# Attention: separate places and separate loads of an input tile for the transposes and for the residual sum

## What was changed

The eight places of the input tiles become four places `XI` for the statistics and transposes and four places `XR` for the residual sum, and each tile of `x_in` is loaded into both. A load into `XI` waits for the normalisation of the tile four before; a load into `XR` waits for the store of the tile four before. In the loop SyncE issues the `XI` load of tile n+9 at the head of step n, then waits for the sum of tile n, stores it, and loads tile n+3 into `XR`, which first waits for the store of tile n-1. GpSimd waits for the `XR` load ahead of each sum. A wait of ScalarE for one store ahead of the first gate product becomes a wait of SyncE for all stores at the end of its attention part.

```diff
--- before.py
+++ after.py
@@ -109,8 +109,11 @@
         def PT0(n):
             return kb(136 + 4 * (n % 2))
 
+        def XI(t):
+            return f32(144 + 4 * (t % 4))
+
         def XR(t):
-            return f32(144 + 4 * (t % 8))
+            return f32(160 + 4 * (t % 4))
 
         def XS0(u):
             return kb(176 + 2 * (u % 2))
@@ -160,7 +163,7 @@
         def source(u):
 
             if u < 32:
-                return XR(u)
+                return XI(u)
             if u < 40:
                 return f32(96 + 4 * (u % 4))
             return XP((u - 40) % 8)
@@ -174,7 +177,8 @@
             + ["xadd", "radd", "c_gam", "c_bet", "c_add", "t_w2k"]
             + ["consts", "wv_in", "wq_in", "wk_in", "cast_gu0", "cast_gu1", "cast_w", "gb_in", "tx_in",
                "tres_st", "cw_in"]
-            + ["x_in%d" % i for i in range(8)] + ["xa_st%d" % i for i in range(8)]
+            + ["x_in%d" % i for i in range(4)] + ["xr_in%d" % i for i in range(4)]
+            + ["xa_st%d" % i for i in range(4)]
             + ["xf_in%d" % i for i in range(4)] + ["gu_in%d" % i for i in range(4)]
             + ["wd_in%d" % i for i in range(4)] + ["xp_in%d" % i for i in range(3)]
             + ["rx_in%d" % i for i in range(4)] + ["rx_st%d" % i for i in range(4)]
@@ -216,7 +220,7 @@
         def wait_dram(eng, t, layer):
 
             if layer == 0:
-                eng.wait_ge(S["xa_st%d" % (t % 8)], 16 * (t // 8 + 1))
+                eng.wait_ge(S["xa_st%d" % (t % 4)], 16 * (t // 4 + 1))
             else:
                 c = C_OF[t]
                 eng.wait_ge(S["xc_st%d" % (c % 2)], 16 * (c // 2 + 1))
@@ -611,7 +615,7 @@
                 for i, u in enumerate(us):
                     x = source(u)
                     if u < 32:
-                        dv.wait_ge(S["x_in%d" % (u % 8)], 16 * (u // 8 + 1))
+                        dv.wait_ge(S["x_in%d" % (u % 4)], 16 * (u // 4 + 1))
                     elif u < 40:
                         dv.wait_ge(S["xf_in%d" % (u % 4)], 16 * ((u - 32) // 4 + 1))
                     else:
@@ -917,9 +921,7 @@
                 for i in range(48):
                     k = 56 * B + i
                     ac.wait_ge(S["gate"], 48 * B + i + 1)
-                    if k == 0:
-                        ac.wait_ge(S["xa_st0"], 64)
-                    elif i >= 2:
+                    if i >= 2:
                         ac.wait_ge(S["pair_free"], k - 1)
                     elif B:
                         ac.wait_ge(S["pair_free"], 56 * (B - 1) + 48)
@@ -1054,6 +1056,7 @@
                         po.dma_start(out=s_l1w[n - 12][:, :], in_=l1w[n - 12][:, :]).then_inc(S["cast_w"], 16)
                     elif n < 29:
                         cast_gu(1, n - 17)
+                    po.wait_ge(S["xr_in%d" % (n % 4)], 16 * (n // 4 + 1))
                     po.wait_ge(S["o_apply"], n + 1)
                     po.tensor_tensor(out=XR(n), in0=Y(n), in1=XR(n), op=ALU.add).then_inc(S["xadd"], 1)
 
@@ -1152,19 +1155,22 @@
             def attention():
                 sp.dma_start(out=IDN, in_=identd[:, :]).then_inc(S["consts"], 16)
                 sp.dma_start(out=CAU, in_=causald[:, :]).then_inc(S["consts"], 16)
-                for t in range(8):
-                    sp.dma_start(out=XR(t), in_=rows(x_in, t)).then_inc(S["x_in%d" % t], 16)
+                for t in range(9):
+                    x_load(t)
+                for n in range(3):
+                    xr_load(n)
                 for n in range(32):
+                    if n + 9 < 32:
+                        x_load(n + 9)
                     if n == 27:
                         for dc in (6, 7):
                             wait_fill(sp, ("G", 7, dc))
                         for f in range(4):
                             xf_load(f)
                     sp.wait_ge(S["xadd"], n + 1)
-                    sp.dma_start(out=rows(xa, n), in_=XR(n)).then_inc(S["xa_st%d" % (n % 8)], 16)
-                    if n + 8 < 32:
-                        sp.wait_ge(S["xa_st%d" % (n % 8)], 16 * (n // 8 + 1))
-                        sp.dma_start(out=XR(n + 8), in_=rows(x_in, n + 8)).then_inc(S["x_in%d" % (n % 8)], 16)
+                    sp.dma_start(out=rows(xa, n), in_=XR(n)).then_inc(S["xa_st%d" % (n % 4)], 16)
+                    if n + 3 < 32:
+                        xr_load(n + 3)
                     if n == 28:
                         sp.wait_ge(S["xst"], 34)
                         xf_load(4)
@@ -1178,12 +1184,24 @@
                         sp.wait_ge(S["cast_gu0"], 16 * 12)
                         for ch in range(4):
                             gu_chunk(ch)
+                for i in range(4):
+                    sp.wait_ge(S["xa_st%d" % i], 16 * 8)
                 sp.wait_ge(S["xst"], 40)
                 sp.dma_start(out=GAM, in_=gamma[:, :]).then_inc(S["gb_in"], 16)
                 sp.dma_start(out=BET, in_=beta[:, :]).then_inc(S["gb_in"], 16)
                 sp.wait_ge(S["s_ps"], 32)
                 sp.dma_start(out=MSK, in_=maskad[:, :]).then_inc(S["gb_in"], 16)
                 sp.dma_start(out=ID4, in_=ident4d[:, :]).then_inc(S["gb_in"], 16)
+
+            def x_load(t):
+                if t >= 4:
+                    sp.wait_ge(S["xst"], t - 3)
+                sp.dma_start(out=XI(t), in_=rows(x_in, t)).then_inc(S["x_in%d" % (t % 4)], 16)
+
+            def xr_load(n):
+                if n >= 4:
+                    sp.wait_ge(S["xa_st%d" % (n % 4)], 16 * (n // 4))
+                sp.dma_start(out=XR(n), in_=rows(x_in, n)).then_inc(S["xr_in%d" % (n % 4)], 16)
 
             def xf_load(f):
                 wait_dram(sp, f, 0)
```

## What the kernel has to compute

```python
def _L0_attn_ref(x, Wq, Wk, Wv):
    q = jnp.einsum('btc,dc->btd', x, Wq)
    k = jnp.einsum('btc,dc->btd', x, Wk)
    v = jnp.einsum('btc,dc->btd', x, Wv)
    qk = jnp.einsum('btd,bsd->bts', q, k) * scale
    qk = jnp.where(causal, qk, -jnp.inf)
    attn = jax.nn.softmax(qk, axis=-1)
    return jnp.einsum('bts,bsd->btd', attn, v)
...
x = L0_attn_x                                  # [16, 2048, 1024] f32
x = x + _layernorm(_L0_attn_ref(_layernorm(x), L0_attn_Wq, L0_attn_Wk, L0_attn_Wv))
x = x + _layernorm(_L0_ffn_ref(_layernorm(x), ...))
# layer 1: the same with its own attention (windows of 32 keys) and feed-forward part
```

## Baseline

| | us |
|---|---|
| time, median of 3 | 2904.78 (2902.52 to 2909.43) |
| time of the profiled execution | 2909.87 |
| span of its slowest core (core 2) | 2908.3 |
| spans of the 8 cores | 2866.7 to 2908.3 |
| PE busy | 2646.1 (91%) |
| DVE busy | 1220.4 (42%) |
| ACT busy | 707.6 (24%) |
| POOL busy | 504.1 (17%) |

### Its profile

One profiled execution on the slowest core, in us unless ns is written; L12 is line 12 of the kernel. 1 busy time (PEld: TensorE's weight loads), 2 busy tenths in 40 slices (PEclk: granted clock), 3 DMA queues, 4 the chain that ended last, 5 costly groups with the idle time before them and its releaser, 6 DMA issues.

```text
span 2908.3 us, 39626 instructions; the slowest of 8 cores (2866.7 to 2908.3 us)
## 1 busy us (share of the span) xinstructions
PE 2646.1 (91%) x13280; PEld 1230.5 (42%) x13280; DVE 1220.4 (42%) x3575; ACT 707.6 (24%) x942; POOL 504.1 (17%) x252
## 2 busy tenths in 40 slices
PE   5848965798999999999999998988999999999998
PEld 2324432344444444444444444444444444444443
DVE  3143423445214555645454464433554454253123
ACT  2222322332112122212212221444222212121110
POOL 0011101111100233123223321211133022011002
PEclk9979987999999999999999999999999999999999
DMA  8256586653623334323423434821433333332221
GB/s 160 37 113 112 106 119 116 126 110 120 167 75 136 116 116 174 107 104 124 145 109 124 153 126 149 203 70 66 149 104 123 139 109 107 127 114 74 74 73 73
DMA packets 91016, 338.00 MB, mean 116 GB/s; under 512 B 9376, under 2 KB 9376, under 8 KB 89728
## 3 DMA queue, kind: packets, MB, share of 16 engines
q1 hardware_dynamic: 79872, 280.93, 27.9%
q0 software_dynamic: 10944, 54.53, 13.1%
HBM read 322.58 MB, written 103.02 MB: 146 GB/s over the span
## 4 chain that ended last, share of the span: by engine, by line
PE 78%; DMA 8%; DVE 7%; issue 3%; ACT 2%; POOL 1%; DVEq 0%; SPq 0%; ACTq 0%; POOLq 0%
PE PS L384 42%; PE PS L404 22%; DMA xa<-A 4%; PE PS L275 3%; PE PS L320 3%; DMA A<-x_in 2%; PE PS L263 2%; PE PS L296 2%; PE PS L253 1%; DMA A<-wvt 1%; DVE BNS L563 1%; DVE BNS L566 1%; PE PS L341 1%; DVE NT L584 1%; POOL A L1058 1%
## 5 line engine op out<-in xcount | busy, mean ns | idle before, releaser
L384 PE MATMUL PS<-A 128*128 128x512 bf16 x6144 | 1353.7, 383 | 31.3 <-DVE A L688 25.2
L384 PEld LDWEIGHTS PS<-A 128*128 128x128 bf16 x6144 | 602.1, 99 | 767.2 <-issue 63.9
L404 PE MATMUL PS<-A 128*128 128x512 bf16 x3072 | 672.8, 379 | 3.0 <-DVE A L688 3.0
L688 DVE SCALAR_TENSOR_TENSOR A<-PS,A 128x512 bf16<-128x512 f32 x384 | 264.5, 691 | 700.8 <-PE PS L384 587.4
L404 PEld LDWEIGHTS PS<-A 128*128 128x128 bf16 x3072 | 298.4, 98 | 354.6 <-issue 4.4
L926 ACT ACTIVATE A<-PS 128x512 f32<-128x512 f32 x384 | 226.4, 592 | 748.5 <-PE PS L384 731.1
L1093 POOL TENSOR_TENSOR A<-A 128x1024 f32<-128x1024 f32 x64 | 150.2, 2347 | 1134.4 <-DVE A L740 1134.4
L857 ACT ACTIVATE A<-PS 128x512 bf16<-128x512 f32 (+5 forms) x246 | 177.3, 727 | 597.3 <-PE PS L253 299.2
L563 DVE BATCH_NORM_STATS2 BNS<-A 128x6 f32<-128x512 f32 x160 | 110.0, 688 | 192.0 <-DMA A<-x_in 107.8
L1058 POOL TENSOR_TENSOR A<-A 128x1024 f32<-128x1024 f32 x32 | 75.0, 2343 | 653.9 <-ACT A L899 653.9
L253 PE MATMUL PS<-IDN,A 128*128 128x128 bf16 x768 | 62.4, 231 | 114.5 <-ACT A L853 113.6
(11 more groups left out here) (97 smaller groups left out, 1412.5 us busy)
## 6 DMA issues: line engine op xcount, KB each, us to landing
A<-s_gu SPq DMA_DIRECT2D x192, 512.0 KB, 3.9
A<-xa SPq DMA_DIRECT2D x64, 512.0 KB, 5.4
A<-xc SPq DMA_DIRECT2D x64, 512.0 KB, 5.0
s_gu<-gu POOLq DMA_DIRECT2D x24, 1024.0 KB, 12.5
A<-x_in SPq DMA_DIRECT2D x32, 512.0 KB, 5.6
xa<-A SPq DMA_DIRECT2D x32, 512.0 KB, 12.0
xb<-A SPq DMA_DIRECT2D x32, 512.0 KB, 2.7
A<-xb SPq DMA_DIRECT2D x32, 512.0 KB, 5.5
```

What stands on the lines that cost most here:

```text
L384: ins = pe.matmul(bank(2 * (k % 3) + sel), A[:, w + cc * 128:w + (cc + 1) * 128], A[:, XF0 + cc * 1024 + half * 512: XF0 + cc * 1024 + (ha ...
L404: ins = pe.matmul(bank(2 * (k % 3) + dh), A[:, H0 + hc * 1024 + j * 128: H0 + hc * 1024 + (j + 1) * 128], A[:, WD0 + hc * 1024 + dh * 512: ...
L688: dv.scalar_tensor_tensor(out=A[:, H0 + hc * 1024 + half * 512: H0 + hc * 1024 + (half + 1) * 512], in0=bank(2 * (k % 3) + 1), scalar=DQ, ...
```

## On the chip

Faster: a run takes 1.6% less time than it did.

| | before | after |
|---|---|---|
| time, median | 2907.1 us | 2864.0 us |
| ratio, 95% interval | | 0.9844 (0.9821 to 0.9867) |
| profiled execution: time, span of the slowest core | 2909.9, 2908.3 us | 2855.2, 2853.6 us |
| spans of the 8 cores | 2866.7 to 2908.3 us | 2838.8 to 2853.6 us |

In some executions, of either kernel, the cores of a die run at a lower granted clock and take longer (3318.6 us before, 2994.0 us after): each median holds one such run, the ratios leave them out. The ratio is 45 us of 2904.8; between the two profiled executions the slowest core gained 54.7 us. The change is faster, by less than half of the 97 us forecast.

The account below looks back on a forecast made before the run. It took TensorE in layer 0's attention to be held up by input loads waiting for stores through one buffer. Terms 85 + 20 - 8 = 97 us less gave 2808 us, range 2780 to 2850 us.

Parts of the forecast that it names:

- the costs of the change: Attention of layer 0: 32 more 512 KB loads, later input loads of tiles 4 to 7, residual's ring; 8 us charged.
- the ring: Layer 0 attention, one buffer: tile n+8 loads only after tile n is stored; a round is store 13.3, load 13.3, once store 43.7 us.
- the 85 us: Layer 0 attention: nearly all of VectorE's 95.1 us wait for input loads goes; 85 counted, other VectorE and ScalarE waits showing behind.
- The clock term: Attention stall stretches: about 120 us hold PE work at clock 0.71 to 0.85, worth an estimated 20 us.
- the delay of the sum: Residual's ring of four: 43.7 us store plus a load must fit in four steps of about 15 us; 8 us charged.
- The strongest way to the other side: Weight conversions: traffic fills DMA engines, stores take 43.7 us, SyncE holds back input loads; about 2925 us; slower: 0.03.

## Looking back

### Why the prediction was wrong: the mechanism held, the sum was twice too large

The prediction gave 2808 us (2780 to 2850): 85 us from freeing the input loads of the stores, 20 us from a higher TensorE clock, less 8 us for the costs of the change, in all 97. The ratio was 0.9844 (0.9821 to 0.9867), 45 us; the median 2864.0 us lies above the range. Where the rest went shows in a kernel with the change's own costs taken out: there TensorE's waits fell by 57.9 us (132.0 to 74.1, mean of the cores) where the sum had 85, all else gave 4.0 us where it had 20, and the costs came to 17.2 us where it had 8.

**The main cause of the gain is as forecast.** VectorE, in order, stands much less for input loads, as these no longer wait for the store of the tile eight before. On the mean of the cores its waits for input loads after 100 us fell from 74.8 to 24.0 us, TensorE's waits in the attention from 132.0 to 88.8 us, and the feed-forward part began 44.7 us earlier (722.8 to 678.1) with its length unchanged. With the bytes of the second load, the late first loads and the order of the queue put right, it began at 660.9 us: taking the store out of the ring is worth 61.9 us there, before the change's own costs of 17.2 us.

**The step that failed first is the 85 us.** It was taken from the 95.1 us that VectorE waited on the slowest core, and nearly all of them were taken as gone. The other cores waited 56.7 to 85.2 us (mean of all 74.8), and the changed kernel still waits 24.0. On that slowest core itself VectorE still waited 28.0 us, and TensorE's waits fell by 61 us (154.6 to 93.3): there too the term was too large. The rate was sound: the sum took 85 of 95.1, and 50.9 us less wait on VectorE came with 43.1 us less wait on TensorE. Nor were all waits of TensorE at hand: in a changed kernel whose five conversions of layer 1 weights were issued after the attention, VectorE waited for no input load after 100 us, and TensorE still 65.4 us, for the other links of a step. With every such wait gone TensorE's waits fell by 132.0 - 65.4 = 66.6 us; the change took 43.1.

**The clock term was three times too large.** TensorE's work from 100 us to the feed-forward part (the stretch less its waits) went from 490.8 to 489.3 us, with 5.0 us more work behind the 100 us mark, since the prologue ended later: 6.5 us, and not 20. The granted clock of the attention rose from 0.91 to 0.94 on the mean, and TensorE's whole busy time fell from 2646.1 to 2643.5 us on core 2. The low clock of the stall stretches (0.71 in one of 41 us with 15.45 us of work) belonged to stretches with little work in them, so little was to be won. The stretches that the term was taken from allow less already, by an estimate: 120 us with 15.45 of 41 us busy are 45 us of work, and at 0.97 in place of 0.71 these take 12 us less, not 20. The clock's worth within the stretches was not measured by itself.

**The costs were 17 us and not 8.** Three were measured. The added bytes: with the second loads cut to 4 KB the feed-forward part began 13.5 us earlier. The late start: with tiles 4 to 7 loaded at once, the start of the prologue's weight product went back from 72.3 to 67.3 us, and the feed-forward part began 7.9 us earlier. The order of SyncE's queue: with the input load ahead of the second load, some 9 us on four cores, and no difference in the time of the kernel. They do not add up, together they came to 17.2. The prediction named the first two and priced neither, and priced the delay of the sum alone: GpSimd did wait, 51.5 us on the mean, mostly off TensorE's path: with the input load put first it waited 96.4 us, and the kernel was no slower.

**The strongest way to the other side came about in part.** The prediction said that traffic could fill the DMA engines during the weight conversions, stores take 43.7 us, and SyncE hold back the next input load. From 300 to 460 us the DMA engines were 0.95 busy on core 2, SyncE waited 53.3 us for a store, and the input load behind it took 33.7 us more. It did not turn the gain round even there: the seven steps in which the conversions are issued took 140.7 us on the mean against 156.2 before, 15.5 us less, since the kernel before stalls in them as well.

**A rival that fell:** that the five conversions explain the shortfall. Moved behind the attention they brought the feed-forward part forward by 24.5 us in the changed kernel and by 36.3 us in the kernel before, so without them the change is worth less (32.8 us). The Trainium skill, DMA: Bandwidth & Descriptors, section Queues, rings and completion order, says that each DMA engine goes round the queues that have work, a packet at a time. The runs agree as far as they go: with the conversions moved behind the attention, 512 KB loads of one queue slowed from a median of 4.7 us to some 41 us while two conversions of another were under way, and the later conversion and the load ended together. From the rows of those 46 us, 160 packets of the conversions' queue held the 16 engines for 77.1% of the time, 3.5 us each, and 720 of the loads' queue for 16.3%, 0.17 us each. By an estimate, if the 128 rows of a load (4 KB each) are spread over the 16 engines, its eight packets on each, every one behind a packet of the conversions, take 30 us, so turns by packet give a slowing of this size. The order of the packets on one engine was not read.

**What stays open:** how much of the 74.1 us of TensorE waits that were left with all three costs out is due to the conversions (the seven steps that hold them took 131.4 us there and 116.2 us in the changed kernel with the conversions moved, so some 15 us by an estimate), and what the second ring (store of tile n-1 before the residual load of tile n+3) costs alone. Neither was tried. The means are of one profiled execution each, and the cores of the kernel before lie 45 us apart, so differences of a few us between them are not firm.

### What to carry to other kernels

Size a stall that is to be removed on all cores and take the mean; the slowest core of one profile is the slowest partly by its share of that very stall (95.1 us here, against a mean of 74.8). Then ask what the bottleneck engine would still wait for: a run or a stretch with the stall away shows the floor (65 us here), and the in-order engine's wait is a bound, not the gain. Compare the same steps of two kernels, not the same window of time: a window from 300 to 460 us showed no gain where the steps with the same conversions had gained 15.5 us. When a buffer is split in two, price the prologue too: half the places means half the loads issued at once.

### What the runs showed of the hardware that was not expected

Two converting DMAs of 2 MB written each, issued together where the DMA engines were 0.25 to 0.47 busy in the stretches around them, held back plain 512 KB loads to 41.8 us (median of the run 4.7), while the queue pair moved 149 GB/s in that stretch, no more than elsewhere. Five of these conversions among gate and up products made the feed-forward part 72.5 us longer in the kernel before and 80.7 us in the changed one, two to over three times what the same five cost inside the attention (36.3 and 24.5 us).
